# First attention with later batches projected inside its loop, output projection in four pieces, weights loaded during the GRU

## The diff under test

Five things change together. The attention's weights, tables and bias are loaded during the GRU into the buffer in which the GRU staged its own weights, once that has been read; later stages use the same buffer. Only the first two batches are projected ahead of the loop, in ten tiles of 256 tokens; the other six batches are projected inside the loop, five tiles in each pass over a batch, through one PSUM bank. The values stay on the chip. `x` is loaded batch by batch inside the loop, and its bias added there by POOL. The output projection of a batch is spread over four quads. The weights' columns are ordered with the head innermost, which makes the stores and loads of the parts long runs.

```diff
 # GRU, SyncE
+            sp.wait_ge(s_prep, PREP + len(SPLITS))
+            w = attention_weights(stage)
+            for to, of in ((w.wq, w_q), (w.wk, w_k), (w.wv, w_v), (w.wo, w_o)):
+                sp.dma_start(to, of.rearrange("(k p) n -> p k n", p=P)).then_inc(s_aw, 16)
...
 # first attention
+    TILE_AT = {0: 0, 1: 1, 2: 2, 4: 3, 6: 4}
...
-        ps_o = [bank("a_o0"), bank("a_o1")]
+        ps_o = bank("a_o")
+        ps_p = bank("a_p")
...
 # SyncE
-            for to, of in ((wq, w_q), (wk, w_k), (wv, w_v), (wo, w_o)):
-                sp.dma_start(to[:], of.rearrange("(k p) n -> p k n", p=P)).then_inc(s_w, 16)
...
-            sp.dma_start(x1[:, :].rearrange("p (i d) -> p i d", d=D),
-                         x.rearrange("b (i p) d -> p (b i) d", p=P)).then_inc(s_w, 16)
...
+                if g == 1:
+                    sp.dma_start(x1[:, bass.ds(b * (QT * D), QT * D)].rearrange("p (i d) -> p i d", d=D),
+                                 x[bass.ds(b, 1)].rearrange("o (i p) d -> p (o i) d", p=P)).then_inc(s_aw, 16)
...
 # TensorE
-            for n in range(NPROJ):
-                blk, tile = divmod(n, QTILES + 1)
...
-                    mm = pe.matmul(ps_s[q][:], w[:, k, cols], hs[:, k, blk * BLK:(blk + 1) * BLK],
-                                   start=(k == 0), stop=(k == KC - 1))
...
+            for n in range(READY + 1):
+                if n < READY:
+                    b, j = divmod(n, NTILE)
+                    wait(pe, s_rope, 2 * (n - 1))
+                    project(n, j, slice(b * T, (b + 1) * T), ps_s[n % 2])
...
+            def unit(u, l, b0):
+                g, b = l % UPB, b0 + l // UPB
+                for k in range(2):
+                    lq, Q = 2 * g + k, 2 * u + k
+                    new, now = tile_of(b, lq, 1), tile_of(b, lq, 0)
+                    for i in range(REP):
+                        if ahead(u):
+                            scores(u + 2, l + 2, 4 * k + i)
+                        scores_t(u, l, k, i)
+                        if i == 1 and new is not None:
+                            pe.wait_ge(s_rope, 2 * new[0] + 1)
+                            swapped(new[0], new[1] % 2, ps_p[:, T:2 * T])
+                        if i == 1 and turns(b, lq):
+                            turn(Q, b, lq)
...
+                    if now is not None:
+                        pe.wait_ge(s_rope, 2 * now[0])
+                        if lq == 0:
+                            pe.wait_ge(s_vout, b + 1)
+                        project(now[0], now[1], bass.ds((b + 2) * T, T), ps_p)
+                    if lq == 7 and not (fixed(b) and b == B - 1):
...
+                        project_v(hb, ps_p)
+                    if not (fixed(u) and Q == 0):
+                        values(Q - 1, ...)
+                    if 2 <= lq <= 5 and finishes(b):
+                        finish(b, lq, (l // UPB + 1) % 2)
...
 # tables and weights
-        "a_wq": a["L0_attn_Wq"], "a_wk": a["L0_attn_Wk"],
+        "a_wq": head_inner(a["L0_attn_Wq"]), "a_wk": head_inner(a["L0_attn_Wk"]),
```

More of the change, by code:

```diff
@@ L59, in wait, with attention_weights, gru_phase @@
         engine.wait_ge(sem, count)
-def gru_phase(nc, seqT, xT, h0T, w_ih, w_hh, b_ih, b_hh):
+WALL = KC * D
+def attention_weights(stage):
+    w = Buffers()
+    w.wq, w.wo = (stage[:, i * WALL:(i + 1) * WALL].rearrange("p (k n) -> p k n", k=KC) for i in range(2))
+    at = 2 * WALL
+    w.wk, w.wv = (stage[:, at + i * KC * P:at + (i + 1) * KC * P].rearrange("p (k n) -> p k n", k=KC) for i in range(2))
+    at += 2 * KC * P
+    w.cos, w.sin = (stage[:, at + i * T:at + (i + 1) * T] for i in range(2))
+    at += 2 * T
+    w.bout = stage[:, at:at + D]
+    return w
+def gru_phase(nc, seqT, stage, xT, h0T, w_ih, w_hh, b_ih, b_hh, w_q, w_k, w_v, w_o, b_out, rope_cos, rope_sin, s_aw):
     G = GATES * KC
@@ L476, in first_attention @@
         hs = seqT[:, :].rearrange("p (c n) -> p c n", c=KC)
-        wq, wo = (sb(n, [P, KC, D]) for n in ("wq", "wo"))
-        wk, wv = (sb(n, [P, KC, P]) for n in ("wk", "wv"))
+        w = attention_weights(stage)
+        wq, wo, wk, wv, cos, sin, bout = w.wq, w.wo, w.wk, w.wv, w.cos, w.sin, w.bout
         swap = sb("swap", [P, P])
[L480 to L488, removed]
+        q_raw, q_cos, q_sin, q_rot, q_rest = ([sb(f"q_{n}{i}", [P, T]) for i in range(2)]
+                                              for n in ("raw", "cos", "sin", "rot", "rest"))
+        parts = [sb(f"parts{i}", [P, 3, T], BF16) for i in range(2)]
+        hb = sb("hb", [P, KC, T])
         ident = sb("ident_a", [P, P])
@@ new lines, in fixed, with ahead, tile_of, before @@
+        def fixed(u):
+            return isinstance(u, int)
+        def ahead(u):
+            return not (fixed(u) and u + 2 >= UNITS)
+        def tile_of(b, lq, back):
+            at = lq - back
+            if at < 0:
+                at, b = at + 8, b - 1
+            if at not in TILE_AT or fixed(b) and not 0 <= b < B - 2:
+                return None
+            return NTILE * (b + 2) + TILE_AT[at], TILE_AT[at], b + 2
+        def before(n, j):
+            return n - 1 if j == 0 else n - 2
@@ new lines, in stored, with use, turns, finishes @@
+        def stored(j, b):
+            return NTILE + (3 * (b - 2) + j // 2 if j % 2 == 0 else 2 * (b - 2) + j // 2)
+        def use(b, lq, fin):
+            if fixed(b) and b == 0:
+                return lq - 2
+            if fixed(b) and b == B:
+                return TURNS * b - 6 + lq
+            return TURNS * b - 6 + lq + max(0, min(lq - 2, 4)) + fin
+        def turns(b, lq):
+            return not (fixed(b) and b == 0 and lq < 2)
+        def finishes(b):
+            return not (fixed(b) and b == 0)
@@ L566, in first_attention, with run_units @@
+        def run_units(eng, unit, first_max):
+            first_max()
+            for u in range(BODY):
+                unit(u, u, 0)
+            with eng.Fori(1, B // 2 - 1) as j:
+                for l in range(BODY):
+                    unit(j * BODY + l, l, 2 * j)
+            for l in range(BODY):
+                unit(UNITS - BODY + l, l, B - 2)
         block = ctx.enter_context(nc.Block())
@@ L578, in load @@
[L578 to L587, removed]
@@ L605, in _, with store, load_keys @@
-            for i in range(2):
-                sp.wait_ge(s_pst[i], 16 * NPROJ // 2)
-                sp.wait_ge(s_vst[i], 16 * NBLK // 2)
+            sp.dma_start(swap[:], rope_swap).then_inc(s_aw, 16)
+            def store(n, j, b, i):
+                sp.wait_ge(s_p2, n + 1)
+                to = k_parts[bass.ds(b, 1)] if j == 0 else q_parts[bass.ds(b, 1), j - 1]
+                sp.dma_start(to.rearrange("o (i r) t -> r (o i) t", r=P), parts[i][:]).then_inc(s_pst[i], 16)
+            def load_keys(b, q):
+                for at, part in enumerate(K_ROWS):
+                    rows = k_parts[bass.ds(b, 1), part * P:(part + 1) * P, :].rearrange("o (d h) t -> (o d) (h t)", h=KVH)
+                    to = k_st[q][at * HD:(at + 1) * HD, :, :]
+                    sp.dma_start(to.rearrange("d h t -> d (h t)"), rows).then_inc(s_loadk, 16)
@@ L609, in store_max, with load_queries @@
+            def load_queries(b, q, g):
+                at = 0
+                for n in Q_ROWS:
+                    rows = q_parts[bass.ds(b, 1), g, 0:n * P, :].rearrange("o (d h) t -> (o d) (h t)", h=UH)
+                    to = q_st[q][at * HD:(at + n) * HD, g * UH:(g + 1) * UH, :]
+                    sp.dma_start(to.rearrange("d h t -> d (h t)"), rows).then_inc(s_loadq[g % 2], 16)
+                    at += n
             def store_max(u, l):
@@ L629, in _ @@
-            with sp.Fori(1, B // 2 - 1) as j:
-                body(j, False)
-            body(B // 2 - 1, True)
+            for n in range(READY):
+                b, j = divmod(n, NTILE)
+                store(n, j, b, n % 2)
+                if n == 1:
+                    sp.wait_ge(s_pst[0], 16)
+                    load_keys(0, 0)
+                if 1 < n <= NTILE:
+                    g = n - 2
+                    sp.wait_ge(s_pst[(n - 1) % 2], 16 * ((n - 1) // 2 + 1))
+                    load_queries(0, 0, g)
@@ L633, in _ @@
+            run_units(sp, unit, lambda: store_max(0, 0))
         @block.gpsimd
@@ L676, in split_max, with unit @@
                     .then_inc(s_msplit, 1)
-            for u in range(BODY):
-                split_max(u, u)
-            with pool.Fori(1, B // 2) as j:
-                for l in range(BODY):
-                    split_max(j * BODY + l, l)
+            for n in range(READY + 1):
+                if n < READY:
+                    rotated(n, 1, n % 2)
+                if n > 0:
+                    last_part(n - 1, (n - 1) % 2)
+                if n < READY:
+                    remainder(n, 1, n % 2)
+            def unit(u, l, b0):
+                g, b = l % UPB, b0 + l // UPB
+                for k in range(2):
+                    lq = 2 * g + k
```

(219 more changed lines are left out.)

271 lines of the change are left out of this document (98 added, 173 removed).

## The program it belongs to

```python
def _L0_attn_ref(x, Wq, Wk, Wv, Wo, b_out):      # x is the GRU's output, [8, 256, 512]
    q = (x @ Wq).reshape(b, T, N_HEADS, hd).transpose(0, 2, 1, 3)
    k = (x @ Wk).reshape(b, T, N_KV_HEADS, hd).transpose(0, 2, 1, 3)
    v = (x @ Wv).reshape(b, T, N_KV_HEADS, hd).transpose(0, 2, 1, 3)
    q = _apply_rope(q, cos, sin)
    k = _apply_rope(k, cos, sin)
    ...
    attn = jax.nn.softmax(scores, axis=-1)
    ...
    return ctx @ Wo + b_out
...
x = x + _L0_attn_ref(_L0_cond_ref(cond_2048, x, ...), L0_attn_Wq, ...)
x = x + _L0_ffn_ref(_L0_cond2_ref(x, cond_2048, ...), ...)
```

## Baseline

| what | value |
|---|---|
| time, median of 3 runs | 3102.12 us (3100.08 to 3102.41) |
| profiled execution, its own time | 3096.9 us |
| profiled execution, span | 3095.1 us |
| PE busy | 2790.2 us (90%) |
| DVE busy | 1887.9 us (61%) |
| ACT busy | 1355.3 us (44%) |
| POOL busy | 782.3 us (25%) |
| moved by DMA | 258.41 MB, 83 GB/s mean |

### Profiler output for the unedited kernel

How to read it: one execution, slowest core, us unless ns; L and a number is a source line. 1 busy time by engine, 2 the same in 40 slices (tenths; PEclk the granted TensorE clock), 3 DMA queues, 4 the chain that set the end, 5 groups by cost and what they waited for, 6 DMA issues and landing times. The chain is left out here.

```text
span 3095.1 us, 102279 instructions
## 1 busy us (share of the span) xinstructions
PE 2790.2 (90%) x39174; PEld 2116.8 (68%) x39174; DVE 1887.9 (61%) x7109; ACT 1355.3 (44%) x3564; POOL 782.3 (25%) x1712
## 2 busy tenths in 40 slices
PE   7999999999999675889849999998799799999997
PEld 3499999999999244666512333324699799999996
DVE  4377777777777215555467766773553577777774
ACT  3243444444443123445415666664322455555553
POOL 0022222222222352000141122200034244444442
PEclk9955555555555897999969999998799899999998
DMA  3000000000000454665143433422111598999886
GB/s 136 1 1 0 0 0 0 0 0 0 0 0 0 136 101 48 60 60 54 21 89 62 93 75 72 87 53 73 62 33 38 176 238 242 235 233 240 242 228 153
DMA packets 152487, 258.41 MB, mean 83 GB/s; under 512 B 20352, under 2 KB 77952, under 8 KB 149232
## 3 DMA queue, kind: packets, MB, share of 16 engines
q1 hardware_dynamic: 128208, 201.21, 26.9%
q0 software_dynamic: 23104, 49.36, 9.1%
q10 hardware_dynamic: 1056, 6.29, 0.5%
HBM read 199.18 MB, written 61.04 MB: 84 GB/s over the span
## 5 line engine op out<-in xcount | busy, mean ns | idle before, releaser
L1448 PE MATMUL e_gu<-x_hi,gu_hi 128*128 128x256 f32 x1512 | 430.3, 285 | 14.7 <-DVE d_lo L1679 7.2
L1448 PE MATMUL e_gu<-x_hi,gu_lo 128*128 128x256 f32 x1512 | 429.6, 284 | 0.0
L1448 PE MATMUL e_gu<-x_lo,gu_hi 128*128 128x256 f32 x1512 | 428.0, 283 | 0.0
L1274 DVE TENSOR_REDUCE neg_max<-c_s 128x1 f32<-128x512 f32 x512 | 317.7, 684 | 127.0 <-PE c_s L1342 126.2
L1218 ACT ACTIVATE probs<-c_t 128x512 f32<-128x512 f32 x512 | 281.3, 597 | 159.8 <-PE c_t L1351 158.8
L410 PE MATMUL ps_r<-h,w_lo 128*128 128x8 f16 x4096 | 332.5, 169 | 0.0
L414 PE MATMUL ps_n<-h,w_hi 128*128 128x16 f16 x4096 | 331.5, 174 | 0.0
L410 PE MATMUL ps_n<-h,w_lo 128*128 128x8 f16 x4096 | 326.8, 168 | 0.0
L414 PE MATMUL ps_z<-h,w_hi 128*128 128x16 f16 x4096 | 317.9, 174 | 0.0
L414 PE MATMUL ps_r<-h,w_hi 128*128 128x16 f16 x4096 | 314.3, 174 | 0.0
L410 PE MATMUL ps_z<-h,w_lo 128*128 128x8 f16 x4096 | 313.1, 168 | 0.0
(11 more groups left out here) (276 smaller groups left out, 6970.1 us busy)
## 6 DMA issues: line engine op xcount, KB each, us to landing
raw_gu<-w_gate_up SPq DMA_DIRECT2D x49, 1408.0 KB, 6.3
raw_d<-w_down SPq DMA_DIRECT2D x49, 512.0 KB, 7.2
q_parts<-parts SPq DMA_DIRECT2D x32, 384.0 KB, 2.8
q_st<-q_parts SPq DMA_DIRECT2D x48, 256.0 KB, 10.9
q_st<-q_parts SPq DMA_DIRECT2D x96, 128.0 KB
raw_d<-w_down SPq DMA_DIRECT2D x49, 192.0 KB, 7.2
k_parts<-parts SPq DMA_DIRECT2D x20, 384.0 KB, 8.4
k_st<-k_parts SPq DMA_DIRECT2D x16, 384.0 KB
```

The costliest lines, as they stand in the source:

```text
L1274: nc.vector.tensor_reduce(neg_max[l % 2][:, i:i + 1], ps_s[RING[i]][:], AX_X, ALU.max, negate=True)\
L1448: mm = pe.matmul(into[0:rows, half * TILE:(half + 1) * TILE], a[:, k, off:off + rows], b[:, k, :], start=(k == 0 and n == 0), stop=(k == K ...
```

## On the chip

Faster: a run takes 2.3% less time than it did.

The changed kernel takes 3026.91 us (median of 4 runs, 3025.07 to 3029.49) against 3101.1 us for the kernel before (median of 4): a ratio of 0.9769, 95% interval 0.9755 to 0.9782, or 74 us less. The prediction was 3042 us, range 3010 to 3070.

The account below looks back on a forecast made before the run. PE was taken to bound the loop, with no engine full ahead of it. 3102 less 143 removed plus 88 added gave about 3047 us; DVE's output-projection waits going too made it 3042, range 3010 to 3070.

Parts of the forecast that it names:

- The balance of the move: Projections: about 92 us go ahead of the loop; 82 us of PE work and 6 us of waits enter it.
- the 3.5 that was put: Ahead of the loop: each of ten half-size tiles takes 3.5 us, 35 us in all plus a few.
- 117 us were to go: Ahead of the loop: the 25.1 us wait for loads and about 92 us of projections go.
- The projections were read as 20 even tiles: Ahead of the loop: 20 tiles about 6.6 us apart, each waiting on its chain through PE, ACT, DVE and POOL.
- The 25.1 us wait for weights and x: Ahead of the loop: all 25.1 us go, as weights load during the GRU and x inside the loop.
- The 17.0 us wait at the loop's head: Loop's head: the 17.0 us wait for parts goes, as batch 0's loads are issued while batch 1 is projected.
- The output projection was to save 9.5 us: Loop: spreading it hides most of PE's 9.5 us wait for ACT's copy; DVE's waits there go too.
- 0.2 us of PE wait: Loop: allowed for each of 30 tiles, 6 us, for the path through ACT and DVE with one bank.
- The 2.2 us more for each tile: Rival, in the loop: 30 tiles each stall PE about 2.2 us more, 66 us, time 3108; slower given 0.05.
- Other stages were to keep their times: Outside the first attention: GRU, second attention and experts should keep their times.

## Afterwards

### Why the prediction was right, and where its steps were not

The main cause is that PE waits less in the first attention: its idle time there fell from 110.1 to 49.8 us, which is 60 of the 68 us that this stage lost, at nearly the same PE work (425.5 and 417.9 us). No single edit carries it. Put back alone, the loads at the attention's start cost 0.56% of the time (17 us), the output projection in one chain 0.58% and the loads of parts in runs of 512 bytes 0.64%. The largest edit, projecting six of eight batches inside the loop, gave nothing that can be measured: with all tiles put back ahead of the loop, and the rest of the change kept, the kernel took 3028.94 us against 3026.91.

- **The balance of the move.** The prediction took 92 us off the projections and put 82 us of PE work and 6 us of waits into the loop, nearly even. It was right in kind: for the 30 tiles that moved, 88.5 us ahead of the loop against 90.3 in it. A half-size tile takes 2.94 us, not the 3.5 that was put.
- **Ahead of the loop, 117 us were to go (25 of loads, 92 of projections); 131.5 went.** The term that was mis-sized is the projections, taken as 130 us that become 38. They were counted from 1045 us of the span, but PE's first projection ran at 1030.74 us. Up to the first scores at 1175.98 us they took 145.2 us, and the ten half-size tiles took 33.2. So 112 us went there, 20 more than predicted; ahead of the first projection 17.4 went, 8 fewer than predicted for the loads, and 2 in the first scores.
- **The projections were read as 20 even tiles.** They held two single waits that no tile explains, both inside what was counted as going. PE stood 14.2 us ahead of the first scores, because it waits for ACT's copy of the last values; that copy stood behind the last tile, and this tile's rotation on POOL behind DVE's addition of the bias to all of `x`. Adding the bias by batches on POOL, in the kernel before and with nothing else changed, cut that wait to 5.7 us and the time by 0.29% (9 us; in its trace the loop, 5.6 us longer, gave part of it back). In the changed kernel the first scores do not wait for that copy at all (0.5 us, for DVE). PE also stood 9.8 us for one copy by ACT, while ACT stood 19.3 us behind the store of an earlier tile, issued after batch 0's loads; that one was not tried alone.
- **The 25.1 us wait for weights and x was to vanish.** It shrank to 7.6 us, in which POOL and DVE fill constant tiles. Loading both at the attention's start again cost 0.56% by the ratios (17 us) and 9.6 us of the stage by the trace.
- **The 17.0 us wait at the loop's head was to go because batch 0 is loaded early.** It went, but that reason is wrong, and the term came true by luck: batch 0 was loaded during the projections in the kernel before too, and the wait was for batch 1, whose parts are loaded while the loop runs. What took most of it away is that the changed kernel loads the queries by groups of eight heads. Neither the runs of 512 bytes with grouped loads nor all tiles ahead of the loop brought such a wait back. Loading whole batches at once, with both of these, did: 9.5 us at the loop's head and 33.9 us over seven batches (3080.52 us). With the single chain and the loads at the attention's start put back as well, only the 9.5 us were left (3063.85 us). The rest of the 14.1 us that the longest wait had before can belong to the values, which no longer go through memory.
- **The output projection was to save 9.5 us and about 5 of DVE's waits.** All waits on its bank fell from 23.4 to 14.1 us, 9.3 instead of 14.5, and those for ACT's copy of the context from 10.8 to 3.9. With the single chain put back the stage was 8.3 us longer and the kernel took 3042.29 us.
- **0.2 us of PE wait were allowed for each tile in the loop.** It was 0.5 (15.1 us for 30), because the cosine waits for ACT's copy, and ACT stands 26.5 us behind stores of tiles that have not landed. With loads in runs of 512 bytes those two were 42.0 us (ACT) and 21.9 us (PE), and the kernel took 3043.07 us. The 2.2 us more for each tile, by which the time would have been 3108 us, did not come.
- **Other stages were to keep their times.** They did, to within 0.3 us.

The predicted 60 us are 117 ahead of the loop less 57 in it. The traces show 131.5 less 63.6, which is 68: two errors of 14 and 7 us that partly cancel, which is luck. The medians lie 6 us further apart than these two traces. What stays open: with the move, the early loads, the grouped loads, the long runs and the four pieces all undone, 34 of about 72 us remain (ratio 0.9889). Ahead of the loop that kernel lacks the two single waits of 14.2 and 9.8 us. By how much the half-size tiles, the values that stay on the chip and the bias on POOL each account for the 34 us was not split.

### What to carry to other kernels

Work moved from a stretch that waits into a stage that PE fills gains at most the time that PE was idle in that stretch, less the waits that it brings into the stage: here 14.1 us of waits went ahead of the loop and 12.0 came in it. List the idle time of PE in both stages, wait by wait, before counting the move as a gain. Look for the single long waits first: here a bulk load, a bulk addition beside the last tile, and loads of a whole batch in front of a store that ACT waited for. When several such edits come together, undo each alone and all at once, since they need not add up: here the one with all undone was faster than one with less undone (3063.85 and 3080.52 us).

### What the runs showed of the hardware

A POOL addition that started beside a DVE addition of two tensors on the chip did not slow down in proportion, it stood: 9.71 us instead of 1.27, ending 1.12 us after DVE's 9.31 us had ended, while with DVE's addition gone all 20 took 1.26 to 1.27 us. The Trainium skill, "SBUF — State Buffer", section "SBUF: two separate sides", says that VectorE and GpSimd share one pair of ports; between a VectorE instruction with two inputs in SBUF and a GpSimd instruction that reads SBUF, the one that starts first holds the pair to its end and the other is blocked. This trace agrees: both additions read two tensors in SBUF, and DVE's started 0.72 us earlier.

Waits cost PE twice here. With whole batches loaded at once in short runs PE idled 32.3 us more in the loop than with grouped loads in long runs (57.6 and 25.3). Its granted clock there was 0.92 of full speed instead of 0.98, as means of the two levels of 1.2 and 2.4 GHz, and the same instructions were busy 16.9 us longer. Around the wait of 9.5 us at the loop's head (1160 to 1180 us) the clock was 0.74; in the next 20 us, in which PE was busy throughout, it was 1.00.
